# Local attention in units of one head from each of four row bands, as pairs of 64 queries with 128 keys; the first expert's weights prepared inside the attention loop

## The diff under test

A plain unit is now one head (`o`) of each of the four row bands, and each head is two blocks of 64 queries with the 128 keys that belong to them: eight score matmuls of 128 columns, the two blocks of a band (upper and lower half of the output partitions) issued one after the other. Four banks hold the scores of one unit, and the scores of unit k+1 wait until VectorE has read all of unit k. The 192-wide tiles become 128 wide on every engine, a unit has four transposes for six, the copy of the third part of the transposed probabilities falls away, and the values are applied by eight matmuls of 64 columns, with a second copy of the values (`vs`, shifted by 64 rows) made by DMA. The rearranged copy of the keys (`ka`) is gone. Apart from that, the load and the split of the first expert's weights move from behind the loop into 18 of its last 20 steps, in 12 smaller operations on GpSimd.

```diff
-            ka = sa("ka", [P, 2, 2, SUP, KW])
             gqt = sa("gqt", [P, 2, SW])
             v3 = sa("v3", [P, 2 * SUP, H // 2, 3, HD])
-            vp = sa("vp", [P, 2 * SUP, H // 2, 2 * HD])
+            vs = sa("vs", [P, 2 * SUP, H // 2, 3, HD])
             wqt = xts0[:, 0, :].rearrange("p (g d) -> p g d", g=2)
             mx = [sa(f"mx{j}", [P, 4]) for j in range(2)]
             lmx8 = sa("lmx8", [P, GH])
 
-            units = wraw[:].rearrange("p k n -> p (k n)").rearrange("p (j c k) -> p j c k", j=3, c=4)
+            units = wraw[:].rearrange("p k n -> p (k n)")[:, 0:16 * P].rearrange("p (j c k) -> p j c k", j=4, c=4)
             sub = [units[:, j] for j in range(2)]
-            prob = [units[:, 2], prob1[:], prob2[:], sa("prob3", [P, 4, KW])[:]]
+            prob = [units[:, 2], prob1[:], prob2[:], units[:, 3]]
...
-                        src, to = v3[W:P, n % (2 * SUP)], vp[:, (n + 1) % (2 * SUP)]
-                        sp.dma_start(to[0:W, :, 0:HD], src[:, :, 0, :]).then_inc(prev_v[n % 4], 16)
-                        sp.dma_start(to[W:P, :, HD:], src[:, :, 2, :]).then_inc(prev_v[n % 4], 16)
+                        here, nxt = n % (2 * SUP), (n + 1) % (2 * SUP)
+                        sp.dma_start(vs[W:P, here], v3[0:W, here]).then_inc(prev_v[n % 4], 16)
+                        sp.dma_start(vs[0:W, nxt], v3[W:P, here]).then_inc(prev_v[n % 4], 16)
...
-                        G.tensor_copy(ka[:, b, :, :, 0:P], kt[:, b, :, W:].rearrange("p g (i k) -> p g i k", i=SUP))
-                        if s_:
-                            G.tensor_copy(kt[:, b, :, 0:W], kt[:, 1 - b, :, SW:]).then_inc(m["win_k"], 1)
-                            g.wait_ge(m["win_k"], s_)
-                        G.tensor_copy(ka[:, b, :, :, P:], kt[:, b, :, 0:SW].rearrange("p g (i k) -> p g i k", i=SUP)[:, :, :, 0:W]).then_inc(m["prev_k"], 1)
+                        G.tensor_copy(kt[:, b, :, 0:W], kt[:, 1 - b, :, SW:]).then_inc(m["prev_k"], 1)
...
+                    F0 = NU * (NS - 1) + 1
+
+                    def first(j):
+
+                        if j == 0:
+                            g.wait_ge(m["proj_ps"], NPC * NS)
+                            g.wait_ge(m["s_ps"], NU * (NS - 1))
+                            g.wait_ge(m["xt_out"], 16)
+                            for q in range(4):
+                                g.wait_ge(sc_out[q], 16 * (NT // 4))
+                            for a_, w_ in enumerate((w1v, w3v)):
+                                G.dma_start(first13[:, :, a_, :], w_[0]).then_inc(m["stage0"], 16)
+                        if j == 9:
+                            g.wait_ge(m["st_done"], 4)
+                            G.dma_start(first2[:], w2v[0]).then_inc(m["stage0"], 16)
+                        if 5 <= j < 13:
+                            k_, a_, lo = (j - 5) // 4, (j - 5) // 2 % 2, (j - 5) % 2
+                            hi_ = w13h[:, 0, k_, a_, :]
+                            if lo:
+                                g.wait_ge(m["st_done"], j - 5)
+                                G.tensor_tensor(w13l[:, 0, k_, a_, :], first13[:, k_, a_, :], hi_.bitcast(F32), ALU.subtract).then_inc(m["st_done"], 1)
+                            else:
+                                g.wait_ge(m["stage0"], 32)
+                                G.tensor_copy(hi_, first13[:, k_, a_, :]).then_inc(m["st_done"], 1)
+                        if 14 <= j < 18:
+                            c_, lo = 4 * ((j - 14) // 2), (j - 14) % 2
+                            hi_ = w2h[:, 0, c_:c_ + 4, :]
+                            if lo:
+                                g.wait_ge(m["st_done"], j - 6)
+                                G.tensor_tensor(w2l[:, 0, c_:c_ + 4, :], first2[:, c_:c_ + 4, :], hi_.bitcast(F32), ALU.subtract).then_inc(
+                                    m["st_done" if j < 17 else "w_split"], 1)
+                            else:
+                                g.wait_ge(m["stage0"], 48)
+                                G.tensor_copy(hi_, first2[:, c_:c_ + 4, :]).then_inc(m["st_done"], 1)
...
+                        if F0 <= k < F0 + 18:
+                            first(k - F0)
...
-                    for a_, w_ in enumerate((w1v, w3v)):
-                        G.dma_start(first13[:, :, a_, :], w_[0]).then_inc(m["stage0"], 16)
-                    g.wait_ge(m["stage0"], 32)
-                    G.tensor_copy(w13h[:, 0], first13[:]).then_inc(m["st_done"], 1)
-                    g.wait_ge(m["st_done"], 1)
-                    G.tensor_tensor(w13l[:, 0], first13[:], w13h[:, 0].bitcast(F32), ALU.subtract).then_inc(m["st_done"], 1)
-                    g.wait_ge(m["st_done"], 2)
-                    G.dma_start(first2[:], w2v[0]).then_inc(m["stage0"], 16)
-                    g.wait_ge(m["stage0"], 48)
-                    G.tensor_copy(w2h[:, 0], first2[:]).then_inc(m["st_done"], 1)
-                    g.wait_ge(m["st_done"], 3)
-                    G.tensor_tensor(w2l[:, 0], first2[:], w2h[:, 0].bitcast(F32), ALU.subtract).then_inc(m["w_split"], 1)
...
-                            h, nh = halves(k)
-                            for q in range(nh):
-
-                                await_(pe, m["s_rd"], it, 8 * HV, h + q - 2)
-                                dst = bank[(h + q) % 3]
...
+                                if s_:
+                                    pe.wait_ge(m["prev_k"], s_)
                                 else:
-                                    g2, j = u // 2, 2 * (u % 2) + q
-                                    for o in range(2):
-                                        keys = ka[32 * j:32 * j + 32, b, g2, i, :] if o == 0 else kt[32 * j:32 * j + 32, b, g2, P * i:P * i + KW]
-                                        last_ = T.matmul(dst[:, KW * o:KW * o + KW], qt[32 * j:32 * j + 32, b, o, g2, P * i:P * i + P],
-                                                         keys, start=True, stop=True)
-                                    last_.then_inc(m["s_ps"], 1)
+                                    pe.wait_ge(m["consts"], 1)
+                            if k:
+                                pe.wait_ge(m["s_rd"], 2 * k)
+                            if u < 0:
+                                lat = lmask[:, NL - 2 - 2 * t:][:, 0:NL]
+                                T.matmul(bank[0][:].rearrange("p (h n) -> p h n", h=GH), ident_b[:],
+                                         lat.rearrange("p (o n) -> p o n", o=1).broadcast_to([P, GH, NL]), start=True, stop=False)
+                                T.matmul(bank[0][:], gqt[:, b, P * i:P * i + P], gkbd[:].rearrange("p h n -> p (h n)"),
+                                         start=False, stop=True).then_inc(m["s_ps"], 1)
+                            else:
+                                g2, o = u // 2, u % 2
+                                for j in range(4):
+                                    for w_ in range(2):
+                                        c0 = P * i + W * w_
+                                        last_ = T.matmul(bank[j][W * w_:W * w_ + W, 0:P], qt[32 * j:32 * j + 32, b, o, g2, c0:c0 + W],
+                                                         kt[32 * j:32 * j + 32, b, g2, c0:c0 + P], start=True, stop=True)
+                                last_.then_inc(m["s_ps"], 1)
 
                         n = k - LT
                         if 0 <= n < NT * UN:
-                            u = unit(n)[1]
                             pe.wait_ge(m["p_sc"], n + 1)
                             if n:
                                 pe.wait_ge(m["pt_a"], n)
                             pr = prob[n % 4].rearrange("p a b -> p (a b)")
-                            if u < 0:
-                                for c in range(4):
-                                    last_ = T.transpose(bank[4][:, P * c:P * c + P], pr[:, P * c:P * c + P], ident[:])
-                            else:
-                                await_(pe, m["pt_d"], None, 0, plain(n))
-                                for q in range(2):
-                                    c0 = 2 * KW * q
-                                    T.transpose(bank[4][:, 2 * P * q:2 * P * q + P], pr[:, c0:c0 + P], ident[:])
-                                    T.transpose(bank[4][:, 2 * P * q + P:2 * P * q + 2 * P], pr[:, c0 + 2 * P:c0 + 3 * P], ident[:])
-                                    last_ = T.transpose(bank[5][:, P * q:P * q + P], pr[:, c0 + P:c0 + 2 * P], ident[:])
+                            for c in range(4):
+                                last_ = T.transpose(bank[4][:, P * c:P * c + P], pr[:, P * c:P * c + P], ident[:])
                             last_.then_inc(m["pt_ps"], 1)
...
-                            last_ = project(p, bank[3], (part,))
+                            last_ = project(p, bank[5], (part,))
...
-                                c0 = P * (u // 2)
-                                dst = [bank[6][32 * (2 * (u % 2) + q):32 * (2 * (u % 2) + q) + 32, c0:c0 + P] for q in range(2)]
```

(134 more changed lines are left out.)

13 lines of the change are left out of this document (removed).

## What the kernel has to compute

```python
xn = layernorm(x)
# local: 16 heads of 16; blocks of 64 queries, each against its own 64 keys and the 64 before
Kw = concat([Kp[:, :, :-1], Kp[:, :, 1:]], axis=3)       # 128 keys for each block of 64 queries
base = (j > i) & (j <= i + W)                             # W = 64
out_l = softmax(mask(Qb @ Kw.T / 4)) @ Vw
# remote: 8 heads, 64 pooled latents, causal
out_r = (softmax(mask(GQ @ GK.T / 4)) @ GV) @ r_out_w
attn = (sigmoid(Q.gate_l) * out_l + sigmoid(Q.gate_r) * out_r) @ w_out
# experts: 8, each token takes expert 0 and the best of the other 7
ffn = sum_e gates[:, e] * ((silu(xn @ W1[e].T) * (xn @ W3[e].T)) @ W2[e].T)
return x + attn + ffn
```

## Where the time went without the edit

| | |
|---|---|
| median of 3 runs | 1265.67 us |
| profiled execution, its own time | 1265.27 us |
| its span in the trace | 1263.5 us |
| TensorE matmul busy | 1194.1 us (95%) |
| VectorE busy | 682.9 us (54%) |
| ScalarE busy | 586.9 us (46%) |
| GpSimd busy | 511.7 us (40%) |

### One profiled run, no edit

One profiled execution on the slowest core, in us unless ns is written; L12 is line 12 of the kernel. 1 busy time (PEld: TensorE's weight loads), 2 busy tenths in 40 slices (PEclk: granted clock), 3 DMA queues, 4 the chain that ended last, 5 costly groups with the idle time before them and its releaser, 6 DMA issues. The chain is left out here.

```text
span 1263.5 us, 25837 instructions
## 1 busy us (share of the span) xinstructions
PE 1194.1 (95%) x8452; PEld 985.1 (78%) x8453; DVE 682.9 (54%) x2302; ACT 586.9 (46%) x1751; POOL 511.7 (40%) x388
## 2 busy tenths in 40 slices
PE   5998999999999999997199999999999899999998
PEld 5966777777777777775188898898888788888887
DVE  6578777777777777674033333333334344444444
ACT  3355777686877777785022222222222233333332
POOL 7033787545454545455560550633632111111110
PEclk9978999999999999999599999999999999999999
DMA  8560323000000000001232303223220111111110
GB/s 250 200 178 7 84 90 85 14 10 2 10 2 10 2 10 2 16 2 67 97 118 93 125 29 129 75 78 129 88 69 17 42 51 51 50 50 50 50 33 17
DMA packets 81221, 78.37 MB, mean 62 GB/s; under 512 B 37744, under 2 KB 70640, under 8 KB 80880
## 3 DMA queue, kind: packets, MB, share of 16 engines
q1 hardware_dynamic: 67312, 39.54, 10.9%
q0 software_dynamic: 9600, 33.56, 7.7%
q10 hardware_dynamic: 4224, 4.19, 1.0%
HBM read 48.51 MB, written 26.74 MB: 60 GB/s over the span
## 5 line engine op out<-in xcount | busy, mean ns | idle before, releaser
L436 POOL TENSOR_TENSOR prob<-prob,fs 128x768 f32<-128x768 f32 (+1 forms) x120 | 165.9, 1382 | 168.5 <-DVE fs L934 137.7
L905 DVE CUSTOM_DVE_ANT_0 wraw<-bank,mask 128x192 f32<-128x192 f32 x512 | 152.8, 354 | 92.0 <-PE bank L592 89.8
L1028 ACT ACTIVATE prob<-wraw,mx 128x192 f32<-128x192 f32 x384 | 170.0, 449 | 3.5 <-DVE mx L905 2.8
L1184 PE MATMUL bank<-weights,fxh 128*128 x608 | 168.0, 398 | 1.3 <-DVE fxl L1236 1.2
L1340 PE MATMUL bank<-exh,weights 128*128 128x512 f32 x512 | 159.1, 392 | 2.8 <-PEq L1072 2.8
L1003 ACT COPY xts<-bank 128x512 f32<-128x512 f32 x160 | 93.7, 586 | 124.8 <-PE bank L612 111.6
L1184 PEld LDWEIGHTS bank<-weights,fxh 128*128 128x128 f32 x608 | 112.4, 190 | 23.3 <-issue 1.9
L1322 POOL DMA_INDIRECT gat<-yg_rows,slot x32 | 30.4, 949 | 242.8 <-DVE acc L1402 203.0
L1241 DVE TENSOR_TENSOR hs<-sl,bank 128x512 f32<-128x512 f32 x76 | 52.3, 688 | 136.7 <-ACT sl L1108 136.6
L1203 PE MATMUL bank<-weights,hth 128*128 x608 | 112.1, 285 | 2.2 <-DVE htl L1248 2.2
L1340 PEld LDWEIGHTS bank<-exh,weights 128*128 128x128 f32 x512 | 96.3, 189 | 22.8 <-issue 3.0
(11 more groups left out here) (236 smaller groups left out, 2764.6 us busy)
## 6 DMA issues: line engine op xcount, KB each, us to landing
st<-in_w_t POOLq DMA_DIRECT2D x21, 1024.0 KB, 8.0
xg_rows<-zrow SPq DMA_DIRECT2D x1, 4864.0 KB, 17.1
xin<-xg_rows SPq DMA_DIRECT2D x38, 128.0 KB, 2.0
yg_rows<-ysb SPq DMA_DIRECT2D x38, 128.0 KB, 1.7
acc<-in_x SPq DMA_DIRECT2D x8, 512.0 KB, 5.2
xn_rows<-xn_t ACTq DMA_DIRECT2D x8, 512.0 KB, 3.7
xn_cols<-xnt SPq DMA_DIRECT2D x1, 4096.0 KB, 11.9
xn_t<-xn_rows SPq DMA_DIRECT2D x32, 128.0 KB, 2.1
```

The source lines that it names most:

```text
L436: G.tensor_tensor(pv_, pv_, f_.rearrange("p (h o) -> p h o", o=1).broadcast_to([P, h_, n_]), ALU.mult).then_inc(m["p_sc"], 1)
L905: ins = V.tensor_tensor_reduce(sub[k % 2][:, c, :], bank[(h + q) % 3][:, KW * o:KW * o + KW], mask[:, 0 if (it is None and t == 0) else 1, ...
L1028: ins = A.activation(prob[k % 4][:, c, :], sub[k % 2][:, c, :], ACT.Exp, scale=-1.0, bias=mx[k % 2][:, c:c + 1], accum_out=sm[k % 4][:, c: ...
L1184: last_ = T.matmul(bank[2 * q + ab][:], st_[:, k, :], wt[:, bass.ds(par, 1), k, ab, 512 * q:512 * q + 512].rearrange("p o f -> p (o f)"), ...
```

## Timing with the edit

Change in run time: -9.5%.

The changed kernel takes 1144.91 us (median of 4 runs, 1141.37 to 1146.36) against 1265.03: a ratio of 0.9046 with a 95% interval of 0.9023 to 0.907, 120 us faster.

The account below looks back on a forecast made before the run. The prediction took TensorE to set the pace in the attention loop, and its idle time before the first expert as the second gain: 1265.7 - 40 (loop) - 24 (passage), about 1202 us, range 1170 to 1234.

Parts of the forecast that it names:

- TensorE sets the pace in the loop: Attention loop: only shortening TensorE's own instructions counts; narrower tiles on VectorE, ScalarE and GpSimd give nothing directly; loop gains about 40 us.
- Two transposes fewer in a unit: Plain units of the attention loop: two transposes of 0.12 us go, 0.24 us for 128 units, 30 us.
- Scores unchanged at 0.85 us: Plain unit's scores: 16 instructions of 128 columns for 8 of 192, between 0.72 and 1.14 us, taken as 0.85, no change.
- Values 0.70 us for 0.78: Plain unit's values: 16 instructions of 64 columns for 12 of 128, 0.70 us for 0.78, 10 us in all.
- The waits for VectorE's last read: Attention loop: waits for VectorE's last read of a unit should be hidden behind transposes and values; no size given.
- The passage: TensorE's 32.04 us idle before the first expert: some 4 us stay, the loop's last steps get perhaps 4 longer, net 24.
- The rival: Score instructions don't overlap, 1.92 us for 0.86, adding 136 us against 64, near 1338 us; chance of slower 0.04.

## Review

### Why the prediction had the direction and not the size

The main cause of the 120 us is that TensorE now computes the scores and values of a plain unit in more tiles of its array at once (a tile is a band of rows that takes the operands, with the output partitions that it fills). A unit that spreads over four row bands and two halves of output partitions has eight score tiles; its 16 score instructions start eight at a time and take 0.41 us up to the next group, where 8 longer ones started two at a time and took 0.86 before. Spread over two bands instead, with everything else kept, they start four at a time, scores and values take 0.61 and 0.82 us instead of 0.41 and 0.38, and the kernel takes 1191.96 us for 1144.91. So 47 us are shown to be the four bands against two, with the order that this gives the values' instructions, and 18.8 are the move of the weights' split, which a run without it showed. The other 55 or so are the rest of the new unit. There the account is argued from times up to the next group: with two bands, scores in four tiles instead of two take 0.61 us for 0.86, and four transposes 0.49 for six in 0.71, at face value 32 and 28 us over 128 units, and the values 0.82 for 0.78, 5 us more.

- **TensorE sets the pace in the loop, so only its own instructions count.** Right for the kernel before: between 150 and 440 us its matmuls waited 1.2 us for other engines, and the new units alone, with the weights' split left behind the loop, brought 102 us. For the kernel after it no longer holds alone: in the same stretch TensorE waits 5.5 us for VectorE to empty the score banks and 7.2 us for ScalarE to empty the projections' bank.
- **Two transposes fewer in a unit, 0.24 us.** Right: from 0.71 to 0.49 us, 0.22.
- **Scores unchanged at 0.85 us, because 16 shorter instructions replace 8.** This step failed most. The forecast multiplied a time for each instruction, taken from groups that used two or four tiles at once; the scores' time goes by how many rounds the instructions need over the tiles. With two tiles and four instructions in each it was four rounds; with eight tiles and two in each it is two rounds of shorter instructions: 0.41 us up to the next group, 0.45 less, 58 us over 128 units at face value.
- **Values 0.70 us for 0.78.** The same error: four column tiles instead of two, half the columns in each instruction; 0.38 us, 0.40 less, 51 us at face value. Here the number of tiles isn't all: in the run with two bands, two column tiles with eight instructions each would have given some 0.59 us by the same count, and took 0.82, as the second tile started 0.25 us behind the first.
- **The waits for VectorE's last read should be hidden.** Wrong at the remote units. At face value the unit's parts give (2.35 - 1.28) x 128 = 137 us; 102 arrived. With a separate bank for the remote scores of the last tiles, a token tile without projections (five units) fell from 10.62 to 9.79 us, so the one set of banks costs 0.83 us in such a tile. The token tiles with projections are not like it: between 150 and 440 us, some 23 of them, the waits at the score banks are 5.5 us, by estimate 0.24 us a tile, and those at the projections' bank 7.2 us (1.0 before). With two exponentials of 256 columns for four of 128 on ScalarE, which leaves out the right softmax, the kernel took 1131.58 us, 13 us less. These waits are only a part of the 35 us that didn't arrive; the rest stays open. The forecast so had two errors of opposite sign, scores and values held too long and the waits held hidden, and the first was the larger.
- **The passage: about 28 us saved, 4 us lost in the last steps, 24 net.** The passage saved 30.9 us (32.04 to 1.18 us of idle time). But the loop ended 11.2 us later than without that work, since GpSimd was nearly full (5.2 to 6.0 of 6 us) in stretches where its scaling feeds TensorE, which waited up to 2.25 us for it, and the granted clock fell to 0.54 after the stretch in which TensorE was busy 2.97 of 6 us, and to 0.60 at the loop's end. Putting the split back behind the loop cost 18.8 us. The price of this step was undersized, by 7 us, and its saving by 3.
- **The rival, score instructions without any overlap, about 1338 us.** Its condition was the opposite of what the array did: the instructions started eight at a time.

In sum, the forecast gave the new units 40 us for 102, and the move 24 for 18.8.

### What to carry to other kernels

For small matmuls, count how many different tiles of the array (row band of the operands, partitions of the output) a burst touches, and divide its instructions by that; a time for each instruction read from another packing doesn't carry over. Look at the order too: eight instructions in succession to one tile kept the next tile waiting 0.25 us here, which the count alone doesn't give (no run changed that order alone). When a burst gets this short, look next at whose reading frees the output banks, and at a unit of another shape that shares them. Work moved onto an engine that is half idle on average costs its time wherever that engine feeds the critical one in small steps.

### What the runs showed of the hardware beyond that

- The values of a unit, 16 instructions of 64 columns, took 0.82 us up to the next group when eight in succession went to each of two column tiles, and 0.38 us when four in succession went to each of four: more than the factor of two in tiles. With eight in succession the second tile's first instruction started 0.25 us behind the first tile's (385.38 and 385.13 in the trace).
- The order of the eight tiles among themselves made no difference to the burst (0.41 us, bands first or halves first).
- After a stretch in which TensorE was busy 2.97 of 6 us, the granted clock was 0.54 in the next 6 us although TensorE was busy 5.84 of them, and back at 1.00 in the next; the output projection in that stretch took 2.07 us where it takes 1.03 at the full clock.
